# Reciprocal roots on GpSimd, earlier row loads, a half outer product on GpSimd and earlier gate products in a three-layer kernel

### What does this kernel compute?

```python
x = x + attention(layernorm(x), context, Wq, Wk, Wv, Wo)      # 16 query heads, 4 key/value heads
x = x + state_space(layernorm(x), ...)                        # below, the layer around the change
x = x + ffn(layernorm(x), ...)                                # int weights: (w - zero) * scale

# state_space: 1024 channels, 16 states, 128 tokens used
u, gate = split(x @ W_in.T)
u = silu(causal_conv4(u) + conv_b)
dt, B, C = split(u @ Wx.T, [32, 48])
rmsnorm(v, w) = v * rsqrt(mean(v * v) + 1e-6) * w             # of dt, B and C
delta = softplus(rmsnorm(dt) @ Wdt.T + dt_bias)
state = exp(delta * A) * state + (delta * u) * B              # over the tokens
y = sum_n(state * C) + u * D
out = (y * silu(gate)) @ W_out.T
```

### What does the change do?

`root` holds -0.5, and POOL computes (mean + eps) ** -0.5 by an add and a power, for the three RMS norms and for the third layer norm; ACT did both with Ln and Exp. ACT's table load for the Ln/Exp set comes after the squares now. SP loads 2 or 3 units of rows before it waits for the head, and POOL waits for the second norm before its last unit (number 31). The first half of tile 1's outer product is made by POOL, its second half by DVE from PSUM; ACT copies broadcast 1, and its softplus for tiles 2 and 3 comes ahead of broadcasts 2 and 3. `gate_out` of a tile comes one tile earlier on DVE, and so does `mamba_out` on PE.

```diff
-QUIET = -1
+QUIET = 31
+AHEAD = (2, 3, 3)
...
             for h in range(KV):
+                if h < KD - 1:
+                    for _ in range(AHEAD[h]):
+                        load_unit()
                 sp_q.wait_ge(q["head_done"], h + 1)
                 if h < KD - 1:
                     load(w_gate[:, h, :].bitcast(I32), A["gate_w"][:, h, :], "wgate_in")
-                    for _ in range(3):
+                    for _ in range(3 - AHEAD[h]):
                         load_unit()
...
+            def roots(cells, floor):
+                roots_done[0] += 1
+                pool.tensor_scalar(cells, cells, floor, None, ALU.add).then_inc(q["ms_ok"], 1)
+                pool.wait_ge(q["ms_ok"], roots_done[0])
+                return pool.tensor_tensor(cells, cells, root[:, 0:cells.shape[-1]], ALU.pow)
+
+            roots_done = [0]
+            pool.wait_ge(q["sq_ok"], 1)
+            roots(norm[:, 2:5], RMS_EPS).then_inc(q["rms_ok"], 1)
+            pool.wait_ge(q["du_ok"], 1)
+            pool.wait_ge(q["bb_dve"], 1)
+            pool.wait_ge(q["bb_act"], 1)
+            half = slice(0, N // 2)
+            pool.tensor_tensor(dBu[1][:, half, :], B_b[:, half, :], du[:, 1:2, :].to_broadcast([P, N // 2, T]),
+                               ALU.mult).then_inc(q["first_half"], 1)
+            pool.wait_ge(q["bb_act"], 3)
...
+            pool.wait_ge(q["stat_ok"], 3)
+            roots(stats[:, 7:8], LN_EPS).then_inc(q["rstd_ok"], 1)
...
-            act.preload_act_table_set("natural_log_exp_and_others")
...
-            chain(last)
-            chain(act.activation(norm[:, 2:5], norm[:, 2:5], ACT.Ln, bias=eps[:, 1:2]))
-            act.activation(norm[:, 2:5], norm[:, 2:5], ACT.Exp, scale=-0.5).then_inc(q["rms_ok"], 1)
+            last.then_inc(q["sq_ok"], 1)
+            act.preload_act_table_set("natural_log_exp_and_others")
...
             softplus_tail(0)
+            take_bcast(1)
...
             decays(0, 1)
-            act.wait_ge(q["dBu_dve"], 2)
+            softplus_tail(1)
+            act.wait_ge(q["dBu_dve"], 3)
             take_bcast(2)
             take_bcast(3)
-            softplus_tail(1)
...
-            act.wait_ge(q["stat_ok"], 3)
-            rstd(stats[:, 7:8], norm[:, 0:1], eps[:, 0:1]).then_inc(q["rstd_ok"], 1)
             act.preload_act_table_set("exp_and_others")
...
+            dve.wait_ge(q["bb_act"], 1)
             grow(0, 0, pairs[0])
-            take_bcast(1)
+            dve.wait_ge(q["bb_filled"], 4)
+            grow(0, 1, pairs[2])
...
             scan(0, 0)
-            dve.wait_ge(q["bb_filled"], 4)
-            grow(0, 1, pairs[2])
+            grow(1, 1, pairs[2])
             dve.wait_ge(q["dBu_dve"], 2)
             scan(0, 1)
             softplus(1)
-            dve.wait_ge(q["bb_dve"], 2)
-            dve.wait_ge(q["bb_act"], 2)
-            grow(1, 0)
-            grow(1, 1)
-            dve.wait_ge(q["bb_act"], 4)
+            dve.wait_ge(q["bb_act"], 5)
             times_c(0, 0, N // 2, 1)
-            dve.wait_ge(q["bb_act"], 6)
+            dve.wait_ge(q["bb_act"], 7)
             times_c(0, N // 2, N, 2)
-            dve.wait_ge(q["dBu_dve"], 4)
+            dve.wait_ge(q["dBu_dve"], 3)
+            dve.wait_ge(q["first_half"], 1)
...
+                if i == 2:
+                    gate_out(0)
                 if i >= 2:
-                    gate_out(i - 2)
+                    gate_out(i - 1)
                 times_c(i, 0, N if i < DT - 2 else N // 2, 2)
...
             scan(DT - 1, 0)
-            gate_out(DT - 3)
             times_c(DT - 1, 0, N // 2, 1)
...
                 if i < 2:
                     pe.wait_ge(q["delta_ok"], 2 + i)
+                elif i < DT - 1:
+                    for k in range(0 if i == 2 else i - 1, i):
+                        mamba_out(k)
                 else:
                     pe.wait_ge(q["y2_ok"], i - 1)
...
                     elif i == DT - 1 and m >= N // 2 and m % 4 == 0:
+                        if m == N // 2:
+                            mamba_out(i - 1)
                         pe.wait_ge(q["yc_ok"], parts_before(i) + m // 4)
...
-                if i >= 1:
-                    mamba_out(i - 1)
             mamba_out(DT - 1)
```

More of the change, by code:

```diff
@@ L96, in build @@
         norm = fixed.put("norm", [P, 8])
-        eps = fixed.put("eps", [P, 2])
+        eps = fixed.put("eps", [P, 1])
+        root = fixed.put("root", [P, 3])
         neg_max = fixed.put("neg_max", [P, HD + KV * G], F32R)
@@ L199, in build @@
             "deq_int deq_cast deq_sub deq_pool deq_dve nT_filled nT_act nT_dve u_filled g_filled conv_a conv_ok sil_a u_ok gsil_a gs_ok "
-            "ssm_filled rms_ok spn_ok tr_filled dt_ok dt_one diag_ok delta_filled dl_a delta_ok du_ok "
+            "first_half ssm_filled sq_ok ms_ok rms_ok spn_ok tr_filled dt_ok dt_one diag_ok delta_filled dl_a delta_ok du_ok "
             "bb_filled bb_act bb_dve zero_ok dA_ok dBu_dve dBu_pool scan_ok yc_ok yc_pool y_filled x_new y2_ok y2_used x2_ok "
@@ L442, in _ @@
             pool.memset(eps[:, 0:1], LN_EPS)
-            pool.memset(eps[:, 1:2], RMS_EPS)
+            pool.memset(root[:], -0.5)
             pool.memset(neg_max[:].bitcast(F32), 0.0)
@@ L678, in _ @@
             decays(0, 1)
-            act.wait_ge(q["dBu_dve"], 2)
+            softplus_tail(1)
+            act.wait_ge(q["dBu_dve"], 3)
             take_bcast(2)
             take_bcast(3)
-            softplus_tail(1)
             for k in range(4, 8):
                 take_bcast(k)
-            act.wait_ge(q["bb_act"], 6)
-            act.wait_ge(q["bb_dve"], 2)
+            act.wait_ge(q["bb_act"], 7)
+            act.wait_ge(q["dBu_dve"], 3)
             for part in range(2):
@@ L731, in norm_rows @@
                     c = slice(half * D // 2, (half + 1) * D // 2)
-                    dve.tensor_scalar(x_n[:, c], x[:, c], stats[:, 6:7], norm[:, 0:1],
+                    dve.tensor_scalar(x_n[:, c], x[:, c], stats[:, 6:7], stats[:, 7:8] if k == 2 else norm[:, 0:1],
                                       ALU.subtract, ALU.mult).then_inc(q["xn_ok"], 1)
@@ L1242, in broadcast @@
                 if k >= 4:
-                    pe.wait_ge(*((q["bb_dve"], 2) if k < 6 else (q["bb_act"], k - 5)))
+                    pe.wait_ge(q["dBu_dve"], 1 if k < 6 else 3)
+                    pe.wait_ge(*((q["bb_dve"], 1) if k == 4 else (q["bb_act"], k - 4)))
                 for m in range(4):
```

### What does the profiler show before the change?

The page is one execution under the profiler, slowest core; times in us unless marked ns, Lnnn a source line. Parts: engine busy times, 40 slices in busy tenths (PEclk is TensorE's granted clock), DMA queues, the critical chain, the costliest instruction groups (busy, mean ns, idle before and its releaser), DMA issues.

```text
span 362.6 us, 5696 instructions
## 1 busy us (share of the span) xinstructions
PE 339.6 (94%) x2085; PEld 289.1 (80%) x2085; DVE 251.3 (69%) x405; ACT 183.6 (51%) x439; POOL 180.8 (50%) x146
## 2 busy tenths in 40 slices
PE   7998999999999999999999999999868887999996
PEld 7898999999878777777776666798767675889962
DVE  2838454657679777867884464594999999758940
ACT  4443534334376775476558563246899677030000
POOL 1564477579036761996599087860044677100000
PEclk9999999999989999999999999999986999999999
DMA  7833401200085469789958989991007000075000
GB/s 259 284 86 125 148 8 60 64 0 2 10 290 116 133 169 307 196 165 274 339 152 211 335 301 293 316 388 60 0 7 228 1 0 2 0 249 216 2 0 29
DMA packets 26253, 52.79 MB, mean 146 GB/s; under 512 B 3025, under 2 KB 18513, under 8 KB 25714
## 3 DMA queue, kind: packets, MB, share of 16 engines
q1 hardware_dynamic: 23920, 47.84, 42.6%
q10 hardware_dynamic: 2306, 4.59, 3.9%
HBM read 52.16 MB, written 0.26 MB: 145 GB/s over the span
## 4 chain that ended last, share of the span: by engine, by line
PE 73%; DVE 14%; issue 4%; ACT 3%; DMA 2%; POOL 2%; POOLq 1%; SPq 0%; DVEq 0%; ACTq 0%
PE bank L1017 16%; PE bank L1019 15%; PE bank L1018 15%; PE bank L1333 7%; DVE dBu L944 7%; PE bank L1053 4%; PE bank L1078 4%; PE bank L1314 3%; PE bank L1042 2%; DMA w_raw<-in_wv 2%; DVE dBu L951 2%; PE bank L1301 2%; DVE u_c L890 1%; POOL dBu L494 1%; PE bank L1203 1%
## 5 line engine op out<-in xcount | busy, mean ns | idle before, releaser
L867 DVE TENSOR_TENSOR PL<-bank,PH 128x512 fp32r<-128x512 f32 x68 | 46.5, 687 | 24.5 <-ACT bank L583 21.1
L582 ACT ACTIVATE PH<-bank 128x512 fp32r<-128x512 f32 x68 | 40.7, 599 | 42.6 <-PE bank L1019 42.3
L798 DVE TENSOR_REDUCE part_max<-bank 128x2 f32<-128x512 f32 (+1 forms) x72 | 44.0, 655 | 3.6 <-PE bank L1053 3.3
L494 POOL TENSOR_TENSOR dBu<-B_b,du 128x2048 f32<-128x2048 f32 x6 | 27.1, 4525 | 38.4 <-DVE dBu L951 38.4
L1301 PE MATMUL bank<-dBu,ident 128*128 128x128 f32 x256 | 35.1, 302 | 8.4 <-DVE dBu L951 8.3
L1301 PEld LDWEIGHTS bank<-dBu,ident 128*128 128x128 f32 x256 | 33.6, 215 | 9.6 <-DVE dBu L951 9.2
L583 ACT ACTIVATE bank<-bank 128x512 f32<-128x512 f32 x68 | 40.3, 593 | 0.0
L671 ACT ACTIVATE bank<-delta,a_par 128x127 f32<-128x127 f32 x112 | 33.1, 351 | 8.0 <-DVE dBu L944 8.0
L456 POOL TENSOR_SCALAR HH<-c_raw 128x1024 fp32r<-128x1024 f32 x7 | 19.6, 2796 | 33.6 <-PE bank L1019 21.6
L944 DVE TENSOR_TENSOR_SCAN dBu<-bank,dBu 128x1024 f32<-128x1024 f32 x14 | 31.3, 2272 | 0.0
L1017 PE MATMUL bank<-PH,VH 128*97 128x512 f32 (+1 forms) x70 | 30.0, 429 | 0.0
(11 more groups left out here) (178 smaller groups left out, 793.9 us busy)
## 6 DMA issues: line engine op xcount, KB each, us to landing
c_raw<-in_ctx SPq DMA_DIRECT2D x8, 512.0 KB, 4.8
w_gate<-in_gate_w SPq DMA_DIRECT2D x4, 896.0 KB, 6.3
w_up<-in_up_w SPq DMA_DIRECT2D x4, 896.0 KB, 10.1
w_raw<-in_wq SPq DMA_DIRECT2D x4, 768.0 KB, 5.2
WO<-in_wo SPq DMA_DIRECT2D x4, 768.0 KB, 10.5
w_dn<-in_down_w SPq DMA_DIRECT2D x3, 768.0 KB, 8.2
w_inu<-in_w_in ACTq DMA_DIRECT2D x1, 2048.0 KB, 14.0
w_out<-in_w_out SPq DMA_DIRECT2D x2, 768.0 KB, 7.1
```

The costliest lines, as they stand in the source:

```text
L494: pool.tensor_tensor(dBu[i % 3][:], B_b[:], du[:, i:i + 1, :].to_broadcast([P, N, T]), ALU.mult).then_inc(q["dBu_pool"], 1)
L582: act.activation(PH[s % NP][:], scores[s % 3][:, :], ACT.Exp, scale=SCALE)
L798: last = dve.tensor_reduce(part_max[:, 2 * m:2 * m + 2, j], bk[:, 0:2 * w].rearrange("p (g t) -> p g t", g=2), AX_X, ALU.max)
L867: dve.tensor_tensor(PL[s % NP][:], scores[s % 3][:, :], PH[s % NP][:].bitcast(F32), ALU.subtract).then_inc(q["pl_ok"], 1)
```

### What were the times without the change?

| what | value |
|---|---|
| median of 3 runs | 364.77 us (363.99 to 364.85) |
| profiled execution | 364.43 us, span 362.6 us |
| mean granted PE clock | 0.981 of full |
| PE busy | 339.6 us (94%) |
| DVE busy | 251.3 us (69%) |
| ACT busy | 183.6 us (51%) |
| POOL busy | 180.8 us (50%) |
| POOL outer product, 128x2048 | 4525 ns each, 6 of them |
| chain that ended last, share by engine | PE 73%, DVE 14%, issue 4%, ACT 3% |

### What was predicted before the run?

The prediction took one DVE chain (254 to 306 us) as the bound, PE and norms around it; terms -0.5 - 0.3 - 1.0 + 1.3 - 0.5 + 0.2 = -0.8 us, likeliest put at -1.2: 363.6 us (362.2 to 365.4).

### Did it help?

The edit cost 1.3% of the run time.

The changed kernel took 369.16 us (median of 4 runs, 368.54 to 370.59) against 364.54 us for the kernel before (4 runs): ratio 1.0134, 95% interval 1.0102 to 1.0166, so 4.6 us slower. The profiled execution of the changed kernel was one of 370.59 us (span 368.8 us), 1.4 us above its median; read its times with that in mind.

A forecast was written before the change was run, and what follows sets the result against it.

The forecast's parts named there:

- Earlier rows let POOL be done before the second norm: Second norm: POOL working beside it slows its halves to 1.56 us against 1.00; earlier rows avoid that, about -0.5 us.
- The table load leaves the path: Ahead of the squares: the 1.28 us table load goes, two POOL operations cost 0.2 us more than ACT's; -0.3 us.
- The scan of tile 1 moves up by 1.0 us: DVE loses a 1.2 us half outer product of tile 1; ACT's decays limit the gain to about 1.0 us.
- The early gate product stalls for 1.1 us: Tile 2's turn on DVE: tile 1's gate product waits for y, 1.1 us stall plus 0.2 us of gate product.
- One output product less at the end: Layer's end: one 0.9 us output product no longer stands between last y and last output product, about -0.5 us.
- The third root costs 0.2 us: Third norm: its root on POOL replaces a 0.67 us wait and may cost 0.2 us.
- The way to the other side: POOL's power about 1 us slower at both path places, tile 1's y wholly at low clock: 366.3 us; slower, chance 0.14.

### Why was the prediction wrong?

The prediction was 363.6 us (362.2 to 365.4), more likely faster than not; the kernel took 369.16 us against 364.54 us, 4.6 us slower.

The main cause: the three roots of the RMS norms were moved into POOL's program behind its last dequantised units and eight diagonals, and the earlier row loads made just that work 8.8 us later (eight diagonal matrices that PE needs later; POOL ended them at 249.98 us instead of 241.16). The squares that the roots need were done near 246.7 us; the roots started at 250.06. With the row loads alone put back, the kernel took 364.78 us; with the roots alone put back on ACT, 364.71 us; with the diagonals alone moved behind the roots, 365.05 us, while the kernel before took 364.27 us beside those three. Any one of these takes away nearly all of the loss, so it is the two parts of the change together, through one engine's program, that cost it.

The loss in the profiled executions, by stretch (start times from the timelines of DVE and PE, the rest by subtraction; "the scan of tile 1" is the first that waits for ACT's decays, and the feed-forward layer is the next):

| stretch, us | before | changed | row loads put back |
|---|---|---|---|
| start of DVE's products of the norms | 247.73 | 251.31 | 247.47 |
| from there to the scan of tile 1 | 17.87 | 19.71 | 16.77 |
| to tile 2's product with C | 13.17 | 13.72 | 15.06 |
| to the first feed-forward matmul | 43.36 | 43.59 | 44.64 |
| first feed-forward matmul | 322.13 | 328.33 | 323.94 |

Of the 6.2 us, 3.6 us are the wait for POOL. The second row is most of the rest: PE sat idle for 3.76 us before the norms came, and its granted clock was then 0.50 of full from 252 to 258 us, the lower of its two levels (1.2 and 2.4 GHz), where the kernel before has 1.00 from 248 to 258 us; 24 matmul records there took 4.57 us instead of 3.06. 14 unused matmuls in that wait kept the clock at 1.00 and brought the stretch from 19.84 us, in the changed kernel beside it, to 16.77 us. With the row loads put back it was 16.77 us too, and 16.76 us both with the roots back on ACT and with the diagonals moved, all at a clock of 1.00. So the fall of the clock cost about 3 us there, and the new order hid 1.1 us of it. Not all of the 3 us reached the next layer: from DVE's products of the norms to the first feed-forward matmul the 14 matmuls brought 77.38 us to 74.89, about 2.5 us. That they make the whole kernel faster is not shown: it took 369.36 us with them and 371.85 us without, but the intervals overlap. The profiled run of the kernel with row loads put back took 366.2 us, 1.4 us over its median, so the last rows of its column are on the high side.

Point by point:

- *Earlier rows let POOL be done before the second norm, -0.5 us.* This is the step that failed. A part of its small gain came (x_n took 1.23 us instead of 1.56), but not by its reason, and it is not steady: with the same early row loads x_n took from 0.98 to 1.88 us in the five other variants and repeats. POOL ended later, not earlier. The prediction looked at POOL's waits for rows and not at what the row loads themselves wait for. SP goes through its loads in order, and each row load waits until POOL has freed its slot (the buffer for a unit's rows); standing ahead of the gate weights of the last head that brings any, the row loads sent these out at 206.03 us instead of 198.07. The same had made the weights of the two heads before 4.35 and 5.68 us late. The last weights landed at 218.28 us, and POOL began their units then; before, it had begun them at 209.81 us.
- *The table load leaves the path, -0.3 us.* The squares did start when PE's products were there (246.06 us instead of 246.51). But the prediction took POOL to be free when they ended. Even with POOL free, as with the row loads put back, the term was mis-sized: add and power took 1.22 us from start to end (0.25 and 0.89 us with the gap) against 0.54 us for Ln and Exp before, and from the start of DVE's last product of sig and u_c to its products of the norms it was 2.77 us instead of 2.50, a loss of 0.27 us.
- *The scan of tile 1 moves up by 1.0 us.* Right: 16.77 us instead of 17.87 us with POOL on time and PE at its clock, and what it then waits for is ACT's decays (1.14 us), as foretold.
- *The early gate product stalls for 1.1 us.* Right in its mechanism (the product needs tile 1's y, which PE sums at a low clock): 1.54 us with the row loads put back, where that y took 6.73 us. It hangs on the clock: 0.19 us in the changed kernel, where y took 5.38 us, and no wait with the diagonals moved, where y took 3.84 us at a granted clock of 1.00.
- *One output product less at the end, -0.5 us.* It was 0.2 us: from the second half of tile 6's y to the third norm's statistics 8.47 us before and 8.26 us after.
- *The third root costs 0.2 us.* It cost 0.43 us: DVE's wait went from 0.67 to 1.10 us.

With the row loads put back, what is left of the change came out even to slightly slower (1.0029, interval 1.0001 to 1.0057). In its profile the gain of the reordering was paid back by the stall and the slower roots: from DVE's products of the norms to the first feed-forward matmul 76.47 us, against 74.40 us before. But with the roots on ACT and with the diagonals moved, where tile 1's y took 5.31 and 3.84 us, it was 73.97 and 74.06 us, so the new order did gain 0.3 to 0.4 us there; what these two lost, they lost before, as their products of the norms began 1.7 and 1.3 us later than in the kernel before. So even without the failed step no run shows the gain of 1.2 us that was forecast. The way to the other side that the prediction named, a slow power at 366.3 us, was the right engine and, in the main, the wrong reason: not how long POOL takes (0.7 us more for the three roots), but when it is free. The Trainium skill, page "Perfetto Trace Analysis", section "Tensor Engine Instruction (MATMUL, LD_WEIGHTS)", says in passing that GPSIMD works strictly first in, first out; the trace agrees, the roots starting 0.08 us after the diagonals ended and 3.4 us after the squares.

### What carries over to other kernels?

Before moving a short operation on the critical path to an engine that looks half idle, look up what stands ahead of it in that engine's program, and when that ends, at its latest, not on average. Before moving a load up in a queue, look up what it waits for: a load that waits for a free slot holds up every load behind it, and the one behind it may be the one that counts. And price such a wait with what it does to PE: here 3.6 us of waiting brought about 3 us more of slow matmuls, of which about 2.5 us were still there when the next layer began.

### What did the runs show of the hardware?

POOL's eight diagonals took 4.67 to 4.90 us while DVE was idle or took most operands from PSUM, and 10.80 us when they ran beside DVE's products and scans. DVE's side shows it at times: its product of sig and u_c for 2 tiles took 0.42 us alone. Beside POOL's dequantising it took 0.97 and 1.00 us in one profiled execution of the changed kernel, but 0.41 us in the other, where POOL's subtraction that began during it took 1.34 us instead of 1.15 us. The Trainium skill, page "GPSIMD Engine Reference", section "1. Specifications", says that GPSIMD shares its SBUF interfaces with VectorE and contends with VectorE's instructions that have two SBUF inputs; these rows fit that, and no run here isolates it.

On POOL the power of 128x3 numbers took 0.89 us and of 128x1 0.58 us, where the add of the same cells took 0.25 and 0.23 us.

The changed kernel's own time varied more than that of the kernel before (368.54 to 372.84 us over two sets of 4 runs, against 363.10 to 365.94 us over 34). That its path goes through transfers is a likely reason, but not shown: POOL ended the diagonals at 249.98 us in one profiled execution and at 249.24 us in the other, and both took 370.2 to 370.6 us.
